# Feed-forward products in split fp16 with scales from the chip, in a two-layer cross-attention kernel

### What does this kernel compute?

```python
x = x + xattn0(layernorm(x), ctx, mask)      # softmax((xn Wq)(ctx Wk)^T / 4) (ctx Wv) Wo
x = x + ffn0(layernorm(x))                   # relu(xn W1 + b1) kept in the top 4 of 16 blocks, then W2, + b2
x = x + xattn1(layernorm(x), ctx)
x = x + ffn1(layernorm(x))                   # gelu(xn W1 + b1) W2 + b2
```

### What was edited?

The tiles of the feed-forward (w1, w2, rw, xnTf, hT) are fp16 instead of fp32r. Before the split each operand is multiplied by a power of two: 2^11 for the tokens, and for W1, W2, the router and the hidden units one that VectorE works out from the largest absolute value (16 reductions of 128x512 for the two layers, two small TensorE products to carry the maxima across partitions). The results are scaled back where they leave PSUM. Each layer's W1 and W2 are loaded in two whole transfers at steps 0 and 12, instead of sixteen by chunk. h32 has two buffers and hT three instead of one and two; in layer 1 the second product of a chunk comes two slots after its first, instead of one. In the set-up the keys of the first run are projected before its queries, GpSimd's query part waits for rowany instead of for all nine mask steps, the first key, context and bias loads are issued by ScalarE, and the first stacked rows come in parts.

```diff
-        w1 = sb("w1", [P, 2, KT, FF], FR)
-        w2 = sb("w2", [P, 2, NC, D], FR)
+        w1 = sb("w1", [P, 2, KT, FF], F16)
+        w2 = sb("w2", [P, 2, NC, D], F16)
-        h32 = sb("h32", [P, S], F32)
+        h32 = sb("h32", [P, 2, S], F32)
-        xnTf = sb("xnTf", [P, 2, 2, KT, S], FR)
-        hT = sb("hT", [P, 2, 2, S], FR)
+        xnTf = sb("xnTf", [P, 2, 2, KT, S], F16)
+        hT = sb("hT", [P, 3, 2, S], F16)
...
-                        u = first_slot(r, c) + 1
+                        u = first_slot(r, c) + 2
...
+    FIRST_KEYS = (STATS, 4)
+        if (t, s) == FIRST_KEYS:
+            return 0, 0, 1
...
-                need(act, hlo, n, n)
-                act.activation(h32[:, :], ps[:, BANK["h", r, c], :], ACT.Relu if r < B else ACT.Gelu,
-                               bias=b1[:, layer_of(r), c:c + 1]).then_inc(kdrained, 1)
+                need(act, hlo, n - 1, n - 1)
+                if r < B:
+                    act.activation(h32[:, n % 2, :], ps[:, BANK["h", r, c], :], ACT.Relu, bias=h_bias[:, c:c + 1],
+                                   scale=h_scale[:, 0:1]).then_inc(kdrained, 1)
+                else:
+                    act.activation(h32[:, n % 2, :], ps[:, BANK["h", r, c], :], ACT.Gelu, bias=b1[:, 1, c:c + 1],
+                                   scale=down[:, 1, 0:1]).then_inc(kdrained, 1)
...
-                dve.tensor_tensor(hT[:, c % 2, 1, :], h32[:, :], hT[:, c % 2, 0, :].bitcast(F32),
-                                  ALU.subtract).then_inc(hlo, 1)
+                dve.scalar_tensor_tensor(hT[:, n % 3, 1, :], h32[:, n % 2, :], up[:, 1, 3:4], hT[:, n % 3, 0, :],
+                                         ALU.mult, ALU.subtract).then_inc(hlo, 1)
...
-                    dve.tensor_tensor(xi, ps_y[:, k], xi, ALU.add).then_inc(yout, 1)
+                    dve.scalar_tensor_tensor(xi, ps_y[:, k], down_y[:, layer_of(r), 0:1], xi, ALU.mult, ALU.add).then_inc(yout, 1)
...
+            def weight_maxima(l, j):
+                dve.wait_ge(w_ch, 32 * (l + 1))
...
+                dve.tensor_reduce(piece_max[:, j // 4, j % 4:j % 4 + 1], raw, AX_X, ALU.max,
+                                  apply_absolute_value=True).then_inc(piece, 1)
...
-                    if u == 0:
-                        pool.wait_ge(setup_v, V_SETUP)
+                    if n == 0:
+                        pool.wait_ge(setup_v, V_ROWANY)
...
+                pool.tensor_scalar(w1raw[:, :, cols], w1raw[:, :, cols], up[:, l, 0:1], None, ALU.mult).then_inc(upd, 1)
+                pool.tensor_scalar(w2raw[:, c, :], w2raw[:, c, :], up[:, l, 1:2], None, ALU.mult).then_inc(upd, 1)
```

More of the change, by code:

```diff
@@ L61, in merged @@
     T_FIRST = -6
+    W_AT = (0, 12)
+    TOP, X_SCALE = 2.0**14, 2.0**11
     TAIL = NG + 2
@@ L102, in half_at, with project_at, place_of @@
         return None
+    def project_at(t, s):
+        if (t, s) == FIRST_KEYS:
+            return 0, 0, 1
+        for m in range(2):
+            r = at_step(t, PROJ + m)
+            if r is not None and s in (0, 4) and (r, m, s) != (0, 0, 4):
+                return r, m, s // 4
+        return None
+    def place_of(n, kind):
+        return 1 - kind if n == 0 else kind
     V_SLOTS, O_SLOTS = (2, 6), (6, 2)
+    FIRST_KEYS = (STATS, 4)
     def first_slot(r, c):
@@ L151, in slot_turns @@
             yield ("x", r, s // 4), "act", 0
[L152 to L155, removed]
+        if project_at(t, s) is not None:
+            yield ("p", *project_at(t, s)), "act", 1
         r = ffn_at(t, F_TURN, -1)
@@ L169, in slot_turns @@
             yield ("n", r), "act", 0
+        if scales_at(t) is not None and s in (3, 5):
+            yield ("w" if s == 3 else "u", scales_at(t)), "dve", 0
         if 8 * t + s in F_AT:
@@ L268, in merged @@
         kept_all = sb("kept_all", [1, 1], I32)
-        w1 = sb("w1", [P, 2, KT, FF], FR)
-        w2 = sb("w2", [P, 2, NC, D], FR)
+        w1 = sb("w1", [P, 2, KT, FF], F16)
+        w2 = sb("w2", [P, 2, NC, D], F16)
+        w1raw = sb("w1raw", [P, KT, FF], F32)
+        w2raw = sb("w2raw", [P, NC, D], F32)
         b1 = sb("b1", [P, 2, NC], F32)
-        wraw = sb("wraw", [P, 2 * D], F32)
-        h32 = sb("h32", [P, S], F32)
+        xraw = sb("xraw", [P, KT, 2 * P], F32)
+        h32 = sb("h32", [P, 2, S], F32)
         rwraw = sb("rwraw", [P, KT, NB], F32)
-        rw = sb("rw", [P, 2, KT, NB], FR)
+        rw = sb("rw", [P, 2, KT, NB], F16)
         rb = sb("rb", [NB, 1], F32)
-        xnTf = sb("xnTf", [P, 2, 2, KT, S], FR)
-        hT = sb("hT", [P, 2, 2, S], FR)
+        xnTf = sb("xnTf", [P, 2, 2, KT, S], F16)
+        hT = sb("hT", [P, 3, 2, S], F16)
+        piece_max = sb("piece_max", [P, 2, 4], F32)
+        part_max = sb("part_max", [P, 2, 4], F32)
+        whole_max = sb("whole_max", [4, 1], F32)
+        largest = sb("largest", [P, 2, 4], F32)
+        power = sb("power", [P, 2, 4], F32)
+        inverse = sb("inverse", [P, 2, 4], F32)
+        up = sb("up", [P, 2, 4], F32)
+        down = sb("down", [P, 2, 4], F32)
+        down_y = sb("down_y", [P, 2, 1], F32)
+        h_scale = sb("h_scale", [P, 1], F32)
+        h_bias = sb("h_bias", [P, NC], F32)
         lg = sb("lg", [P, TB, NB], F32)
@@ L369, in load_b2, with load_w @@
                 sp.dma_start(b2_b[:, 0, :], ins["b2"][l].partition_broadcast(P)).then_inc(b2_in, 16)
[L371 to L376, removed]
+            def load_w(l):
+                need(sp, wlo, 1 + 2 * NC, l)
+                sp.dma_start(w1raw[:, :, :], ins["w1"][l].rearrange("(k p) c -> p k c", p=P)).then_inc(w_ch, 16)
+                sp.dma_start(w2raw[:, :, :], ins["w2"][l].rearrange("(c p) d -> p c d", p=P)).then_inc(w_ch, 16)
             def rows_out(n, kind):
                 m = n % 2
-                sp.wait_ge(qlo, 2 * n + kind + 1)
+                sp.wait_ge(qlo, 2 * n + place_of(n, kind) + 1)
                 if kind == 0:
@@ L390, in rows_in @@
                 dst = stack_at(n, 0)
+                if n == 0:
+                    for h0, arrived in ((0, stk_first), (2, stk[0])):
+                        for a in range(2):
+                            sp.dma_start(stack[64 * a:64 * a + QROWS, h0:h0 + 2, :],
+                                         img[0, 0].rearrange("(t a) r c -> a r t c", a=2)[a][:, h0:h0 + 2, :]).then_inc(arrived, 16)
+                    return
                 for a in range(2):
@@ L393, in rows_in, with first_keys_in @@
                                  img[n % 2].rearrange("k (t a) r c -> a r (k t) c", a=2)[a]).then_inc(stk[n % 2], 16)
+            def first_keys_in():
+                sp.wait_ge(img_w, 48)
+                for a in range(2):
+                    sp.dma_start(stack[64 * a:64 * a + QROWS, 4:8, :],
+                                 img[0, 1].rearrange("(t a) r c -> a r t c", a=2)[a]).then_inc(stk_first, 16)
             def sums_in(n):
@@ L417, in _ @@
             sp.dma_start(mraw, ins["maskT"].rearrange("(k p) q -> p k q", p=P)).then_inc(m_in, 16)
[L418 to L424, removed]
+            load_wq(0)
             load_bo(0)
@@ L441, in _ @@
                     r = at_step(t, PROJ + m + 1)
-                    if r is not None:
+                    if r is not None and (r, m) != (0, 0):
                         rows_out(2 * r + m, 1)
@@ L456, in _ @@
                     if r is not None:
+                        if (r, m) == (0, 0):
+                            rows_out(0, 1)
+                            first_keys_in()
                         rows_out(2 * r + m, 0)
@@ L468, in _ @@
                 if t == TB * B + PROJ - 2:
-                    load_wqk(1)
+                    load_wq(1)
+                    load_wk()
                 if t == TB * (B - 1) + TURN + 1:
@@ L501, in query_scores @@
             def query_scores(g, qt, pair, masked):
-                if qt == 0 and pair == 0 and g % 2 == 0:
+                if qt == 0 and pair == 0 and g == 0:
+                    pe.wait_ge(stk_first, 64)
+                if qt == 0 and pair == 0 and (g == 1 or g % 2 == 0 and g > 0):
                     pe.wait_ge(stk[(g // 2) % 2], 32 * (g // 4 + 1))
@@ L644, in second_product, with largest_turned, largest_spread @@
                     last.then_inc(yp, 1)
+            def largest_turned(l):
+                pe.wait_ge(part, 3 * (l + 1))
+                bank = bank_of(("w", l))
+                pe.transpose(bank[0:4, 0:P], part_max[:, l, :], ident_sb[:, :]).then_inc(qfilled, 1)
+            def largest_spread(l):
+                emptied(("w", l))
+                bank = bank_of(("u", l))
+                pe.matmul(bank[:, 0:4], whole_max[:, :].to_broadcast([4, P]), ident_sb[0:4, 0:4],
+                          start=True, stop=True).then_inc(qfilled, 1)
             def step(t, masked):
@@ L663, in step @@
                         turn("x", "a", r, s // 4)
[L664 to L667, removed]
+                    if project_at(t, s) is not None:
+                        project(*project_at(t, s))
```

(120 more changed lines are left out.)

100 lines of the change are left out of this document (55 added, 45 removed).

### What did one profiled run look like?

The page is one execution under the profiler, slowest core; times in us unless marked ns, Lnnn a source line. Parts: engine busy times, 40 slices in busy tenths (PEclk is TensorE's granted clock), DMA queues, the critical chain, the costliest instruction groups (busy, mean ns, idle before and its releaser), DMA issues. The chain is left out here.

```text
span 1388.3 us, 22400 instructions
## 1 busy us (share of the span) xinstructions
PE 1296.0 (93%) x7670; PEld 625.3 (45%) x7670; DVE 846.7 (61%) x1601; ACT 787.5 (57%) x1490; POOL 592.6 (43%) x707
## 2 busy tenths in 40 slices
PE   3799999999999999999999999999999999999998
PEld 1322335444454544445444444323233233888887
DVE  3887866465565655655565565678778784344442
ACT  1277675555545555555555555576767778444443
POOL 6454453635436454454534543334433203543440
PEclk8699999999999999999999999999999999999999
DMA  5454542322413224232141321435435331000000
GB/s 153 95 130 134 136 121 62 88 48 84 101 55 89 44 74 102 64 89 50 63 100 47 90 59 53 100 105 146 125 89 123 107 83 56 26 30 16 31 16 31
DMA packets 107251, 111.62 MB, mean 80 GB/s; under 512 B 19840, under 2 KB 86144, under 8 KB 107136
## 3 DMA queue, kind: packets, MB, share of 16 engines
q1 hardware_dynamic: 95872, 93.11, 26.9%
q10 hardware_dynamic: 11264, 17.05, 3.6%
HBM read 63.21 MB, written 46.66 MB: 79 GB/s over the span
## 5 line engine op out<-in xcount | busy, mean ns | idle before, releaser
L841 DVE TENSOR_REDUCE nmax<-ps 128x1 bf16<-128x512 f32 x1024 | 652.7, 687 | 388.0 <-PE ps L508 386.4
L721 ACT ACTIVATE probs<-ps 128x512 f32<-128x512 f32 x1024 | 551.5, 597 | 430.6 <-PE ps L523 428.9
L537 PE MATMUL ps_o<-probs,v_sb 128*32 128x512 f32 x2048 | 272.9, 604 | 10.1 <-ACT oraw L754 6.4
L640 PE MATMUL ps<-w,hT 128*128 128x256 f32 x1536 | 244.7, 293 | 15.1 <-DVE x_sb L894 6.7
L640 PEld LDWEIGHTS ps<-w,hT 128*128 128x128 f32 x1536 | 201.3, 188 | 94.0 <-issue 71.7
L508 PE MATMUL ps<-stack 48*128 48x512 f16 x1024 | 216.6, 384 | 21.7 <-DMA stack<-img 16.4
L622 PE MATMUL ps<-xnTf,w 128*128 128x512 f32 x768 | 207.9, 406 | 4.5 <-ACT probs L721 3.4
L523 PE MATMUL ps<-stack 49*128 49x512 f16 x1024 | 203.5, 386 | 4.6 <-ACT probs L721 3.8
L523 PEld LDWEIGHTS ps<-stack 49*128 49x128 f16 x1024 | 49.8, 93 | 315.7 <-issue 168.4
L622 PEld LDWEIGHTS ps<-xnTf,w 128*128 128x128 f32 x768 | 134.7, 188 | 50.8 <-issue 17.7
L773 ACT ACTIVATE h<-ps,b 128x512 f32<-128x512 f32 x128 | 88.3, 690 | 97.3 <-PE ps L622 77.0
(11 more groups left out here) (81 smaller groups left out, 1074.5 us busy)
## 6 DMA issues: line engine op xcount, KB each, us to landing
img<-qhl SPq DMA_DIRECT2D x192, 128.0 KB
stack<-img SPq DMA_DIRECT2D x64, 384.0 KB, 5.9
oscr<-oraw ACTq DMA_DIRECT2D x64, 256.0 KB, 3.9
cT<-in_ctx SPq DMA_DIRECT2D x16, 512.0 KB, 3.7
rbc<-rscr SPq DMA_DIRECT2D x32, 256.0 KB
num<-oscr SPq DMA_DIRECT2D x32, 256.0 KB
x_sb<-in_x SPq DMA_DIRECT2D x8, 512.0 KB, 4.7
wraw<-in_L_ffn_w SPq DMA_DIRECT2D x32, 128.0 KB, 3.6
```

The lines of the kernel that those rows point to most:

```text
L537: last = pe.matmul(ps_o[32 * j:32 * (j + 1), :], v_sb[:, r % 2, kt * H + (g % TB) * G + j, :], probs[:, n % 3, j, :], start=(kt == 0), sto ...
L640: last = pe.matmul(ps_y[:, tt // 2, tt % 2, :], hT[:, c % 2, a, tt * P:(tt + 1) * P], w2[:, b, c, :], start=(c == 0 and m == 0 and tt % 2 ...
L721: act.activation(probs[:, e % 3, j, :], ps[:, BANK["e", g, kt, j], :], ACT.Exp, scale=1.0 / DH**0.5).then_inc(kdrained, 1)
L841: dve.tensor_reduce(nmax[:, g % 2, c:c + 1], ps[:, BANK["s", g, qt, pair, a], :], AX_X, ALU.max).then_inc(qdrained, 1)
```

### How long did it take before?

| what | value |
|---|---|
| time, median of 3 (range) | 1390.05 us (1389.8 to 1390.79) |
| profiled execution: time, span | 1390.4 us, 1388.3 us |
| busy: PE, DVE, ACT, POOL | 1296.0, 846.7, 787.5, 592.6 us |
| 200 to 890 us: PE, DVE busy | 675.51, 400.04 us |
| 890 to 1175 us (attention alone): PE, DVE busy | 264.84, 220.87 us |
| 1175 to 1388 us (feed-forward of layer 1): PE, DVE busy | 195.90, 81.25 us |
| first products L622, x768 | 207.9 us, mean 406 ns |
| second products L640, x1536 | 244.7 us, mean 293 ns |
| first score product L508 starts | 38.45 us, after 16.38 us idle for the DMA stack<-img |
| L640 idle from 1080 us on | 10.8 us: 6.2 for DVE hT, 4.6 for DVE x_sb |
| maxima L841 on DVE, x1024 | 652.7 us, mean 687 ns |

### What was predicted before the run?

TensorE, busy 93% of the span, was taken to bound the kernel nearly throughout. From 1390 us, 55 (merged stage), 13 (last-stage rate), 6 (last-stage waits) and 6 (set-up) were subtracted, giving 1310 us, range 1275 to 1345.

### What happened to the run time?

Run time went down by 3.0%.

The changed kernel takes 1348.57 us (1347.58 to 1349.61 over four runs) beside 1390.03 us for the kernel before. The ratio is 0.970, with a 95% interval of 0.9685 to 0.9716: 41.5 us less, where 80 were forecast and 45 were the least that the range allowed. The profiled execution took 1347.58 us and its span is 1345.7 us.

The account below looks back on a forecast made before the run.

Parts of the forecast that it names:

- the merged stage's term: Layer 0's feed-forward inside attention: about 1.0 us saved per chunk, 64 us with router products, taken as 55.
- the price of changing operand width: Merged stage: each change between 4-byte and 2-byte operands was said to cost 0.1 to 0.2 us.
- The prediction's discount for waits: Merged stage: 64 us of savings taken as 55, since other engines' waits will eat some.
- The set-up term: Set-up: first score product some 8 us forward, 2 taken back by the 16 added maxima; 6 us in the sum.
- The last stage: Chunk from 2.80 to 2.6 us, saving 13 us; later second product and spare buffers remove perhaps 6 us of waits.
- The other side: Whole kernel: fp16 no cheaper, start gains nothing, maxima and scales delay attention 10 us: 1400 us; slower given 0.03.

### Why was the prediction wrong, and where it was right?

**The cause of the outcome.** The gain is that of the fp16 products. With the types of the five feed-forward tiles changed from fp32r, the 4-byte type of the kernel before, to fp16 and nothing else, the kernel took 1348.25 us, the time of the whole change (1348.57), from 1390. In the last stage, where the products stand among themselves, those of 512 columns start 0.216 us apart in fp16 and 0.233 in fp32r, those of 256 columns 0.109 and 0.117. That is 0.20 us for each of 128 chunks of six first and twelve second products, 25.6 of some 42 us. The Trainium skill, page "TensorE: Matmul & The Clock Gate", section "Back-to-back issue gap", gives 512 / 2.4 + 2.5 ns, about 216, as the gap of an isolated 512-column product at the higher clock, and about 131 ns in a sustained stream. The stream of fp16 products here agrees with the first figure at a granted clock of 1.00, and not with the second; fp32r agrees with neither. In the merged stage, where layer 0's feed-forward runs inside attention, a second effect comes in: each stretch of fp32r products behind score products cost some 0.09 us more than its rate, unless the next operation waited anyway. Six first products took 1.506 us there instead of 1.40; six second products took 0.900 before the value products where fp16 takes 0.759, of which the rate explains 0.05. Of the 25.1 us that fp16 alone gained in this stage the rate is 12.8; the other 12.3, by subtraction, are this effect, less what turned into waits.

**The step that failed** was the merged stage's term: 1.0 us saved per chunk (0.4 at the first product, 0.15 at each of four tiles of the second), 55 us in all. The stage gave 22.6 us, and 25.1 with fp16 alone, 0.39 per chunk: 10.8 us came with the first products' types alone, 0.17 per chunk, and 14.3 with the second's, 0.22. The prediction read gaps of 0.1 us on either side of the fp32r products, and 0.63 us for three second products, as the price of changing operand width. The runs show otherwise.

- The gaps stand between 16-bit products too. After the change the score pair ahead of the first products takes 0.313 us (median; 0.311 before), and the penalty product ahead of the key scores 0.312 (0.322 before). With the penalty product put on 64 of the array's rows, the 0.09 us moved from behind it to ahead of it. So what was read behind the first products' stretch is the change from products on the whole array to products on its halves, which the change to fp16 leaves as it was; the gap ahead of the stretch, in the opposite direction, is read in the same way but was not put to a test of its own. The Trainium skill, page "TensorEngine Tiling (Array Packing)", section "Key Properties", says "Mode switching requires drain"; the trace agrees in that the change costs 0.09 to 0.10 us.
- The 0.63 us were a wait for ScalarE. The operation behind the three second products, the small transpose of maxima, starts 0.14 to 0.15 us after ScalarE's probs end, in 31 of 32 places, before the change and after it. Faster products only wait longer there: 0.63 us became 0.62.
- Width by itself costs next to nothing on the whole array. With fp16 in the first products alone, 16-bit and 4-byte products alternated in the last stage at 2.72 us a chunk, where the rates give 2.70.

What does hang on the type is paid once per fp32r stretch, at its head: the second of six first products starts 0.337 us after the first, the others 0.231 to 0.238 after each other.

Part of what the merged stage did save turned into waits. Over six batch entries in the middle of the stage, fp16 alone saved 18.3 us (515.9 to 497.6) while TensorE's idle time in waits of more than 0.15 us rose from 9.5 to 13.7 us, mostly on hT, x_sb and v_sb (hidden units, tokens and values); the shorter waits ahead of the small transposes are not in this. The prediction's discount for waits was 9 of 64 us; it was the 64 that was wrong.

**The set-up term**, 8 us forward less 2 for the maxima, missed as well. The first score did come 7.7 us earlier. But 5.4 us were lost again by the end of the fourth of the 64 groups of heads (timed by ScalarE's copy of the group's output, the eviction of oraw, numbered from 0), 2.3 being left. At the first of its eight added reductions VectorE waited 2.64 us for the weights' transfer, with score maxima behind it, and 3.3 us went in this one place; the other seven, with what else is added there, took 2.1. With maxima, scales and weight halves two steps later the fourth group ended 4.4 us earlier, but the kernel took 1353.05 us: the scales then stood in front of score maxima (2.4 us lost), weight halves in front of token halves on GpSimd (6.1 us lost with what followed), and the granted clock fell to 0.50 between 138 and 144 us (2.9 us lost). In the merged stage the changed kernel gave back another 2.5 us against fp16 alone; 1.6 of these go between the evictions numbered 13 and 15, while VectorE works out layer 1's scales. That it is this chain was not isolated. In sum the set-up, the scales and the loads brought nothing that the times show: 1348.57 us with them, 1348.25 without.

**The last stage** came out near its forecast: 13 us by rate and 6 by waits, 17.0 measured, with a chunk of 2.60 us. The split was less right, and that the total came out is in part luck. fp16 alone gives 15.8 us, 12.8 by rate and 3.0 besides, so the later second product and the added buffers, from which the prediction had the 6, add 1.2. The changed kernel does need them: with layer 1's second product one slot after the first again it lost 4.2 us in this stage, because the waits on hT came back (4.2 us from none).

**The other side**, fp16 no faster and the set-up a loss, did not come about, although its second half was nearly true: the set-up and scales together were worth nothing measurable.

### What carries over to other kernels?

Before a gap between two products is put down to one property that differs, look for a place where that property does not differ. In the kernel before, the penalty product and the key scores behind it are both 16-bit, and still 0.32 us lay between their starts (602.73 and 603.05 us), as much as between the score pair and the 4-byte products: this row could have told width from tile shape before any run. And ask of each short time what the next operation waits for: the 0.63 us for three products were ScalarE's time, and no faster product could shorten them.

In a schedule with one full engine, time it by a marker that recurs (here the evictions of oraw), since this shows in which stage a gain arises and where it is given back. Look at the granted clock of each stretch before a loss between two markers is given a cause. Work that is added to an engine's queue costs more than its length when it waits for a transfer with other work behind it (3.3 us for a reduction of 0.69 us here), and moving it moves all that hangs on it.

### What was not expected of the hardware?

- fp32r is not as fast as fp16 on wide products: 0.233 us against 0.216 for 512 columns, 0.117 against 0.109 for 256, at a granted clock of 1.00.
- A stretch of fp32r products that follows 16-bit products on halves of the array costs 0.09 to 0.10 us more than its rate; following 16-bit products on the whole array, 0.02 us for the change to 4-byte and back. Halves are not the condition: the extra also stands behind the 4-byte transposes on the whole array (six first products in 1.507 us at 16 places of the merged stage). What makes the difference was not tried.
- The granted clock fell after waits of TensorE, and not each time. With the maxima later, a wait of 3.09 us ended at 183.72 us, and the clock was 0.68 of full speed between 184 and 188 us and 0.79 between 192 and 200; after a shorter one, 1.13 us, it was 0.50, the lower of its two levels (1.2 of 2.4 GHz), between 138 and 144. In the changed kernel a wait of 1.23 us ended at 1135.90 us, the clock was 0.58 between 1136 and 1140 us, and eight value products took 1.9 us where they otherwise take 1.0; in the kernel with the penalty product on half the array the same wait of 1.23 us, ending at 1135.65 us, left it at 1.00.
